# Linear attention on eight Trainium2 cores: dummy matmuls ahead of the stage, one state product per token tile, and another order of the work

## What was changed

Four things change, all in linear attention. TensorE gets seven dummy bfloat16 matmuls (128 by 512, into a score buffer that is overwritten later) before its first transposes and three behind them. It makes one state product per tile, three in all, and GpSimd adds them to prefix sums after VectorE has masked them to their head blocks. The transposed results of the tiles get one PSUM bank, a quarter each, in place of two banks in turn. And the order changes: on VectorE the mask of unit 0 goes ahead of the value norms, the query norms ahead of the mask of unit 2, and the mask of unit 6 ahead of the first store; on TensorE scores(4) goes ahead of results(0), and the turns of the first two results move back behind later scores.

```diff
--- before.py
+++ after.py
@@ -1507,9 +1507,9 @@
         qt_bank = ctx.enter_context(nc.psum_tensor("li_qt_bank", [P, S], F32))
         val_ps = ctx.enter_context(nc.psum_tensor("li_val", [P, S], F32))
         av = ctx.enter_context(nc.psum_tensor("li_av", [P, S], F32))
-        vt_bank, state_ps = av, val_ps
+        vt_bank, state_ps, turned_ps = av, turn_ps, qt_bank
         sums_bank = (turn_ps, qt_bank)
-        av_bank, turned_bank = (av, val_ps), (turn_ps, qt_bank)
+        av_bank = (av, val_ps)
         st = sb("st", [P, NT, 6])
         mv = sb("mv", [P, NT, 2])
         var = sb("var", [P, NT])
@@ -1558,7 +1558,7 @@
         factors_done = signal("factors")
         vn_done = signal("vn", NT)
         state_sums = signal("state_sums")
-        state_done = signal("state")
+        state_done = signal("state", NT - 1)
         s_ps = signal("s_ps", UNITS)
         mask_done = signal("mask", len(SHARE))
         plain_done = signal("plain", len(BY_POOL))
@@ -1588,6 +1588,13 @@
                 pool.wait_ge(plain_done.sem, plain_done.at(k + 1))
                 pool.tensor_tensor(masked[:, n, :, :], plain[:, k, :, :].rearrange("p b (j q) -> p (b j) q", q=P),
                                    again(m.causal[:, :], 2 * GH), ALU.mult).then_inc(pool_mask.sem, 1)
+
+            def add_states():
+
+                for i in range(1, NT - 1):
+                    pool.wait_ge(state_done.sem, state_done.at(i))
+                    pool.tensor_tensor(state[:, i, :], state[:, i, :], state[:, i - 1, :], ALU.add)\
+                        .then_inc(state_done.sem, 1)
 
             pool.memset(eps_rms[:, :], EPS_RMS).then_inc(eps_done.sem, 1)
             for c, pair in enumerate(PAIRS):
@@ -1604,6 +1611,7 @@
                                again(m.norm_wv[:, :], NT).rearrange("p t (h d) -> p t h d", d=DH),
                                rr[:, QUERY, :, :].unsqueeze(3).to_broadcast([P, NT, H, DH]), ALU.mult)\
                 .then_inc(factors_done.sem, 1)
+            add_states()
             mask(BY_POOL[1])
 
         @block.vector
@@ -1650,7 +1658,7 @@
 
                 dve.wait_ge(factors_done.sem, factors_done.at())
                 dve.wait_ge(avt_ps.sem, avt_ps.at(i + 1))
-                dve.tensor_tensor(branch[:, i, :], turned_bank[i % 2][:, 0:P], factors[:, i, :], ALU.mult)\
+                dve.tensor_tensor(branch[:, i, :], turned_ps[:, i * P:(i + 1) * P], factors[:, i, :], ALU.mult)\
                     .then_inc(branch_done.sem, 1)
                 dve.wait_ge(branch_done.sem, branch_done.at(i + 1))
                 dve.tensor_tensor(m.x[:, i, :], m.x[:, i, :], branch[:, i, :], ALU.add).then_inc(x_done.sem, 1)
@@ -1673,22 +1681,19 @@
             for j in range(GH):
                 dve.tensor_scalar(q_own[:, j, :], q_t[:, :], quad_cols[:, j:j + 1], None, ALU.mult).then_inc(own_done.sem, 1)
             inverse_root(VALUE)
-            norm_values(0)
-            norm_values(1)
             mask(0)
-            norm_values(2)
-            norm_values(3)
+            for i in range(NT):
+                norm_values(i)
             mask(1)
+            inverse_root(QUERY)
             mask(2)
-            inverse_root(QUERY)
             own_blocks()
             mask(4)
+            mask(6)
             store(0)
-            mask(6)
-            store(1)
             mask(7)
-            store(2)
-            store(3)
+            for i in range(1, NT):
+                store(i)
 
         @block.scalar
         def _(act):
@@ -1752,10 +1757,8 @@
             def sum_state():
 
                 pe.wait_ge(vn_done.sem, vn_done.at())
-                for i in range(1, NT):
-                    for before in range(i):
-                        last = pe.matmul(state_ps[:, (i - 1) * D:i * D], y[:, before, :], own_columns(before),
-                                         start=(before == 0), stop=(before == i - 1))
+                for i in range(NT - 1):
+                    last = pe.matmul(state_ps[:, i * D:(i + 1) * D], y[:, i, :], own_columns(i), start=True, stop=True)
                 last.then_inc(state_sums.sem, 1)
 
             def results(i):
@@ -1764,7 +1767,7 @@
                 if i >= 2:
                     pe.wait_ge(avs_done.sem, avs_done.at(i - 1))
                 if i > 0:
-                    pe.wait_ge(state_done.sem, state_done.at())
+                    pe.wait_ge(state_done.sem, state_done.at(i))
                     pe.matmul(out[:, 0:P], state[:, i - 1, :], q_t[:, i * P:(i + 1) * P],
                               start=True, stop=False)
                 for n in (2 * i, 2 * i + 1):
@@ -1784,14 +1787,22 @@
                 pe.wait_ge(avs_done.sem, avs_done.at(i + 1))
                 if i == 0:
                     pe.wait_ge(rr_done.sem, rr_done.at())
-                elif i >= 2:
-                    pe.wait_ge(branch_done.sem, branch_done.at(i - 1))
-                pe.transpose(turned_bank[i % 2][:, 0:P], av_s[:, i, :], m.ident[:, :]).then_inc(avt_ps.sem, 1)
-
+                else:
+                    pe.wait_ge(branch_done.sem, branch_done.at(i))
+                pe.transpose(turned_ps[:, i * P:(i + 1) * P], av_s[:, i, :], m.ident[:, :]).then_inc(avt_ps.sem, 1)
+
+            def keep_busy(times):
+
+                for _ in range(times):
+                    pe.matmul(score[0][:, 0, :], m.ident_bf[:, :], m.sel_q[:, 0, :, :].rearrange("p g c -> p (g c)"),
+                              start=True, stop=True)
+
+            keep_busy(7)
             for i in range(NT):
                 pe.wait_ge(y_done.sem, y_done.at(i + 1))
                 last = pe.transpose(turn_ps[:, i * P:(i + 1) * P], y[:, i, :], m.ident[:, :])
             last.then_inc(yt_ps.sem, 1)
+            keep_busy(3)
             pe.wait_ge(yt_done.sem, yt_done.at())
             pe.matmul(qt_bank[:, :], m.w_lin[:, 0:D], y_t[:, :], start=True, stop=True).then_inc(qt_ps.sem, 1)
             pe.matmul(vt_bank[:, :], m.w_lin[:, D:2 * D], y_t[:, :], start=True, stop=True).then_inc(vt_ps.sem, 1)
@@ -1806,14 +1817,14 @@
             scores(2)
             scores(3)
             sum_state()
+            scores(4)
             results(0)
-            scores(4)
-            turn_results(0)
             scores(5)
             results(1)
             scores(6)
+            turn_results(0)
+            scores(7)
             turn_results(1)
-            scores(7)
             results(2)
             turn_results(2)
             results(3)
```

## What the kernel has to compute

```python
def _L1_attn_ref(X, Wq, Wv, q_norm_w, v_norm_w):
    B, L, D = X.shape                       # L = 512 tokens, D = 128
    H, d = q_norm_w.shape                   # 16 heads of 8
    K = X.reshape(B, L, H, d)
    Q = rms_norm_multihead((X @ Wq.T).reshape(B, L, H, d), q_norm_w)
    V = rms_norm_multihead((X @ Wv.T).reshape(B, L, H, d), v_norm_w)
    W = jnp.cumsum(jnp.einsum('blhd,blhe->blhde', K, V), axis=1)
    out = jnp.einsum('blhd,blhde->blhe', Q, W).reshape(B, L, D)
    return out
...
x = x + _L1_attn_ref(_layernorm(x, axis=-1), ...)
```

## Baseline

| | |
|---|---|
| median time of 3 runs | 377.81 us |
| lowest time | 376.47 us |
| time of the profiled execution | 376.6 us |
| its span, slowest core (core 3) | 374.6 us |
| spans of the eight cores | 369.4 to 374.6 us |
| mean granted TensorE clock, core 3 | 0.895 |
| TensorE busy | 294.5 us, 79% |
| VectorE busy | 258.7 us, 69% |
| ScalarE busy | 204.1 us, 54% |
| GpSimd busy | 108.1 us, 29% |

### One profiled run, no edit

How to read it: one execution, slowest core, us unless ns; L and a number is a source line. 1 busy time by engine, 2 the same in 40 slices (tenths; PEclk the granted TensorE clock), 3 DMA queues, 4 the chain that set the end, 5 groups by cost and what they waited for, 6 DMA issues and landing times. The chain is left out here.

```text
span 374.6 us, 5744 instructions; the slowest of 8 cores (369.4 to 374.6 us)
## 1 busy us (share of the span) xinstructions
PE 294.5 (79%) x2148; PEld 159.2 (42%) x2148; DVE 258.7 (69%) x626; ACT 204.1 (54%) x355; POOL 108.1 (29%) x119
## 2 busy tenths in 40 slices
PE   0576545873989998399998599787999985699995
PEld 0431433321323322257876398432232322267764
DVE  2699966579999961458756464659998833389564
ACT  1146200441748875298886212046876872698882
POOL 1589422999930000222212204230000000022121
PEclk9998555887799999679999768999999999699999
DMA  5429300000000000000000000000000000000001
GB/s 74 93 66 279 112 0 2 1 2 0 0 0 2 2 0 0 2 1 2 3 2 0 2 0 3 2 0 0 2 0 2 2 2 0 0 2 2 2 1 30
DMA packets 11947, 6.46 MB, mean 17 GB/s; under 512 B 3176, under 2 KB 10896, under 8 KB 11920
## 3 DMA queue, kind: packets, MB, share of 16 engines
q1 hardware_dynamic: 11920, 6.10, 6.6%
HBM read 5.83 MB, written 0.26 MB: 16 GB/s over the span
## 5 line engine op out<-in xcount | busy, mean ns | idle before, releaser
L1061 ACT ACTIVATE s_prob<-s_low 128x512 f32<-128x512 f32 x128 | 70.0, 604 | 33.4 <-PE s_low L1160 33.3
L952 DVE TENSOR_REDUCE s_mx<-s_raw 128x1 f32<-128x512 f32 x128 | 80.7, 683 | 9.1 <-PE s_raw L1131 8.6
L1131 PE MATMUL s_raw<-m_kz,s_q 128*128 128x512 bf16 x128 | 49.2, 398 | 14.9 <-DVE s_mx L952 11.0
L1298 DVE TENSOR_TENSOR e_h_lo<-e_h_full,e_h_hi 128x512 bf16<-128x512 f32 x48 | 34.2, 729 | 24.6 <-ACT e_h_full L1401 24.6
L1160 PE MATMUL s_low<-s_q,m_kz 128*128 128x512 bf16 x128 | 48.3, 392 | 3.2 <-ACT s_q L1053 2.3
L1394 ACT ACTIVATE e_h_hi<-e_hid,m_b 128x512 bf16<-128x512 f32 x64 | 44.8, 699 | 10.0 <-PE e_hid L1423 9.9
L896 POOL TENSOR_TENSOR s_rs<-s_va,m_half_pow 128x2 f32<-128x2 f32 (+1 forms) x10 | 7.6, 766 | 130.1 <-DVE s_va L1025 118.0
L1401 ACT ACTIVATE e_h_full<-e_hid,m_b 128x512 f32<-128x512 f32 x64 | 45.0, 703 | 0.0
L1437 PE MATMUL e_yps<-m_w_hi,e_h_hi 128*128 128x128 bf16 x232 | 39.7, 219 | 3.1 <-POOL e_h_lo L1480 3.1
L1480 POOL TENSOR_TENSOR e_h_lo<-e_h_full,e_h_hi 128x512 bf16<-128x512 f32 x16 | 18.7, 1170 | 74.7 <-ACT e_h_full L1401 74.7
L1439 PE MATMUL e_yps<-m_w_hi,e_h_lo 128*128 128x128 bf16 x232 | 39.7, 219 | 0.0
(11 more groups left out here) (336 smaller groups left out, 550.6 us busy)
## 6 DMA issues: line engine op xcount, KB each, us to landing
w_raw<-in_L_ffn_W SPq DMA_DIRECT2D x16, 256.0 KB, 6.2
m_x<-in_L_attn_x SPq DMA_DIRECT2D x1, 256.0 KB, 3.2
mx_phases<-in_L_attn_pos_phases SPq DMA_DIRECT2D x1, 256.0 KB, 8.5
out_x<-m_x SPq DMA_DIRECT2D x1, 256.0 KB, 2.3
m_w_g<-in_L_attn_Wg SPq DMA_DIRECT2D x1, 128.0 KB, 4.2
mx_w_raw<-in_L_ffn_weight SPq DMA_DIRECT2D x1, 64.0 KB, 2.7
m_ffn_bias<-in_L_ffn_bias SPq DMA_DIRECT2D x1, 64.0 KB, 7.7
m_w_pv<-in_L_attn_Wpv SPq DMA_DIRECT2D x1, 64.0 KB, 4.7
```

The lines of the kernel that those rows point to most:

```text
L952: dve.tensor_reduce(mx[:, i, GH * g + j:GH * g + j + 1], raw[n % 3][:, :], AX.X, ALU.max)\
L1061: act.activation(prob[:, GH * i + j, :], low[n % 3][:, :], ACT.Exp).then_inc(exp_done.sem, 1)
L1131: pe.matmul(raw[n % 3][:, :], q1[:, g, i * P:(i + 1) * P], m.kz[:, j, g, :], start=True, stop=True).then_inc(s1_ps.sem, 1)
L1298: dve.tensor_tensor(h_lo[:, e % 2, c, :], h_full[:, c, :], h_hi[:, e % 2, c, :], ALU.subtract)\
```

## A guess before measuring

TensorE was taken to bound the 33 us linear attention stage, VectorE's masks close behind. Gains of 1.2 + 2.0 + 0.5 + 0.5 = 4.2 us gave 373.7 us, range 371.0 to 376.8 us.

## On the chip

New time over old: 1.0064, so slower.

The changed kernel takes 379.38 us (median of 5 executions, 379.0 to 380.19), against 377.81 us before. The ratio is 1.0064 with a 95% interval of 1.0037 to 1.0091: it is slower by about 2.4 us, where 373.7 us and a gain of 4.2 us had been forecast. Some of the medians in this document hold disturbed executions, which the ratios leave out, so the ratios are the numbers to compare.

A forecast was written before the change was run, and what follows sets the result against it.

The forecast's parts named there:

- TensorE bounds the stage: In linear attention, TensorE is busy almost without a break from 212.6 to 237.5 us and sets the length, VectorE's masks close behind.
- Seven dummy matmuls keep the clock near 1.00 in the front, worth 1.2 us up to scores(0): At the stage's start, dummies fill most of a 2.8 us idle gap, so TensorE work up to scores(0) shortens by 1.2 us.
- Scores(1) to (3) get faster, worth 0.5 us more: These 48 instructions, partly at 0.5, fall towards 1.16 us per unit; VectorE's masks then limit the gain to 0.5 us.
- The states shrink from 2.7 to 0.7 us, 2.0 us less: State products: 12 instructions in 2.7 us at about 0.53 become six at full clock in about 0.7 us, saving 2.0 us.
- The new order hides waits and the tail loses little, net a gain of 0.5 us: Results between scores and their masks hide TensorE's waits; GpSimd's sums and late turns lengthen the tail a little: net 0.5 us.
- The strongest way to the other side: Dummies too short, clock stays low as TensorE waits on masks, turned results wait on stores, states' saving lost: about 379 us.

## Review

### Why the prediction was wrong

The main cause of the outcome (379.4 us, slower by 0.64%) is TensorE's clock in the second half of linear attention. In both kernels it falls to 0.50 of full speed with TensorE busy, when the scores have begun. Before, it was back at 1.00 by 20 to 23 us into the stage on every core: on six of the eight at the end of the 2.7 to 2.9 us of state products, on the other two 1.6 and 2.7 us later, in or just behind the results of the first tile, results(0). Products and results(0) are matmuls on 128 rows and stood in one piece. The change halves the products to 1.65 us and puts 16 matmuls of 32 rows, scores(4), between them and results(0); the clock then stays at 0.50 until 26 to 34 us into the stage, and each unit of scores takes 2.08 us in place of 1.16. Both parts count. With one product per tile and the sums on GpSimd alone in the kernel before, and TensorE's order as it was, five of eight cores stayed at 0.50 until 29 to 37 us, and it took 382.0 us; with the products of the changed kernel issued twice and scores(4) still behind them, three cores were back by 19 us and five only at 27 us. Three more runs show it for the order and for the rows. With results(0) ahead of scores(4) again and nothing else undone, the changed kernel took 375.0 us and seven of eight cores were back by about 20 us. And with 24 unused matmuls ahead of the products it took 375.1 us when they had 128 rows and 382.3 us when they had 32.

Point by point, as the prediction put it (4.2 us off 377.8 us gives 373.6 us; the forecast said 373.7):

- *TensorE bounds the stage.* Right. After the change it is busy in 8.50 of 8.50 us in the slow stretch of the slowest core, and the stage's length follows the clock.
- *Seven dummy matmuls keep the clock near 1.00 in the front, worth 1.2 us up to scores(0).* Right, and undersized: on the slowest cores scores(0) starts 7.9 us into the stage in place of 10.6, a gain of 2.7 us. With the dummies put alone into the kernel before, the kernel took 375.1 us, faster by 0.55%; with the dummies taken out of the changed kernel, 382.3 us.
- *Scores(1) to (3) get faster, worth 0.5 us more.* Wrong: the clock falls in them again, and the three take 5.2 us in place of 5.1. The first state product starts 15.1 us into the stage in place of 17.7, all of it won ahead of scores(0).
- *The states shrink from 2.7 to 0.7 us, 2.0 us less.* Mis-sized: they run at 0.50, since the clock falls 3 to 6 us before them, and take 1.65 us. The gain is 1.1 us. The prediction took the low clock before the change as one long stretch that starts in the idle gap. There were two falls: on core 3 the clock was back at 1.00 from 218.1 to 221.5 us and then fell with TensorE busy in 3.45 of 3.45 us. The dummies prevent the first alone; with them the clock still fell on every core, 10 to 12 us into the stage.
- *The new order hides waits and the tail loses little, net a gain of 0.5 us.* This is the step that failed. The rest of the stage behind the products grew from 12.2 to 19.6 us. I read in the profile that work behind the products ran at 1.00, and took this clock as given, though it hung on the work that the change halves and moves. The trace of the kernel before had shown the pattern: a fall ahead of the state products, 0.53 in the stretch that holds them, 1.00 right behind them. GpSimd's sums and the late turns, which I had named as the cost, don't show in the time: with the products issued twice and results(0) ahead of scores(4), the rest of the change left as it was, the kernel took 375.0 us, as with the dummies alone (375.1 us).
- *The strongest way to the other side.* It gave 379 us and a clock that falls and stays low over later work, and this happened, but the reason was partly another: the dummies at the front were not too short, and TensorE was not waiting on masks; it was busy almost all the time (8.50 of 8.50 us), half of it on 32 rows.

So fewer matmuls were slower here: halving the state products alone cost 1.1% of the kernel.

The Trainium skill, page "TensorE: Matmul & The Clock Gate", section "What's actually happening", says that the array is slow by default and that a monitor releases it by how busy it has been recently. The trace agrees that only two levels occur and that idling at the stage's start precedes a fall (core 3 before the change sat idle for 2.83 us, and the clock fell 0.9 us after work resumed). It does not agree that being busy is enough: 8.50 of 8.50 us busy, half of it with 32-row scores, stayed at 0.50, and the measurement decides. The same page, section "Architectural detail: the array is 16× 32×32, not 1× 128×128", says that the array consists of 32 by 32 parts that instructions address in strips of 32; that a 32-row matmul leaves most of them without work fits with the pair of runs above, which differ in rows alone.

Two things stay open. The 128-row results have only 32 columns of weights (128\*32), and how much they count beside a full 128\*128 matmul wasn't tried. And the same unbroken 3.5 us of products and results(0) brought the clock back by 20 us on seven of eight cores with the dummies and the rest of the change, but only on three of eight by 22 us in the kernel with one product per tile alone. So it may also matter when the clock falls ahead of them. With the products issued twice, the three cores that recovered early were those that had fallen late (11.9 to 12.1 us into the stage, against 9.7 to 10.4 us); but with one product per tile alone the three had fallen at 12.1, 13.5 and 13.9 us and the other five at 12.2 to 13.1 us, and no run took this apart.

### What to carry to other kernels

Before you remove or move TensorE work, look at the granted clock stretch by stretch: work that stands just ahead of a rise may be what pays for all that follows, and then leaving it out costs more than it took. Where matmuls on all 128 rows stand among matmuls on 32, try keeping the tall ones together; here the order of two calls was worth over 1% of the kernel. When judging dummy work, look for the next fall behind the one it prevents: here it came in work without a gap.

### What the runs showed of the hardware that was not expected

- Busy is not enough for the clock: with 24 bf16 matmuls of about 310 ns each at the same place, 128 rows brought TensorE back to 1.00 by 17 to 20 us into the stage on all eight cores, 32 rows only by 26 to 37 us.
- The clock falls without idling: on core 3 of the kernel before, it fell at 221.5 us, with TensorE busy in 3.45 of the 3.45 us before and in 6.80 of the 6.80 us behind. The work there was 16-column sums and 32-row scores.
- The mix of scores and results in the second half runs at either level: before the change at 1.00 (8.83 of 8.90 us busy), after it at 0.50 for long stretches (8.50 of 8.50 us busy on the slowest core). Once the clock was back in this mix, it did not fall again in this stage on any core of the ten traces; in the changed kernel it came back inside the mix at 26 to 27 us on three cores, at 32 to 34 us on the other five.
- The eight cores of one execution, with one program, differ: with the state products issued twice, three cores had a stage of 30.7 us and five of 34.7 us. The slowest core sets the time, so what three cores won there (4 us) did not count.
